# First edge pass of a graph network: both rank lookups ahead of the spread, messages in parts, fills in the next pass

## The edit

- The two PSUM tiles `cum` and `found` become `pair[0]` and `pair[1]`: each half h has its counts and then its lookups in `pair[h]`, and TensorE's counts of a block wait until VectorE has read the last block's lookups of that half.
- TensorE does both lookups of block b ahead of the spread of block b-2, and the totals of b between parts 2 and 3 of that spread.
- VectorE's `messages` is split into `open_grid`, seven parts and `close_grid`; the ranks of block b are taken ahead of part 3 and its places ahead of part 5.
- The sync queue's stage waits for the one-hots of the last block in place of its lookups.
- The fills of `scan_d` and `drel_d` move from the first pass to `layer0_rest`, one pair behind each load of rows.

The diff, with little context around each piece:

```diff
@@ -251,8 +251,7 @@
         deg_w = [sb(f"deg_w{j}", [1, W]) for j in range(3)]
-        cum = ps("cum", [P, 2, 512])
-        found = ps("found", [P, 2, 512])
+        pair = [ps(f"pair{h}", [P, 2, 512]) for h in range(2)]
         win = ps("win", [P, 512])[:, 0:W]
@@ -262,7 +261,6 @@
         lo_in = sem("lo_in")
-        cleared = sem("scan_cleared")
         grid_in = [sem(f"grid_in{j}") for j in range(3)]
@@ -274,9 +272,6 @@
         sv = a["pay_d"][z.grid_rows:z.grid_rows + z.sec_rows, :].rearrange("(b p r) w -> b p (r w)", p=P, r=NR * SC)
-        zv = a["scan_d"].rearrange("(b r) w -> b (r w)", b=NBK)
-        fz = a["none"]
-        dv = a["drel_d"][NBK:NR * NBK].rearrange("(b r) p s -> b (r p s)", b=NBK)
         fg = a["fill"][0:z.cells, :].rearrange("(l s) w -> l (s w)", l=P)
@@ -299,7 +294,7 @@
                 def stage(b, i, j):
-                    wait(sp, found_ready, b * 2)
+                    wait(sp, lo_hot_ready, b)
                     sp.sem_inc(starts, 1)
@@ -308,16 +303,12 @@
                     sp.dma_start(sv[at(b)].rearrange("b p w -> (b p) w"), fs).then_inc(filled[j], 16)
-                    sp.dma_start(zv[at(b)], fz).then_inc(cleared, 16)
-                    sp.dma_start(dv[at(b)], a["far"]).then_inc(cleared, 16)
                     two_back(load_grid, b, i, j)
 
                 over_thirds(sp, NBK, stage)
                 load_grid(NBK - 2, NBK // 3 - 1, 1)
                 load_grid(NBK - 1, NBK // 3 - 1, 2)
-                sp.dma_start(a["drel_d"][NR * NBK].rearrange("p s -> (p s)"), a["far"][0, 0:P * NT]).then_inc(cleared, 16)
                 sp.wait_ge(starts, 5 * NBK)
-                sp.wait_ge(cleared, NBK * 32 + 16)
 
@@ -377,7 +368,7 @@
                         sc.activation(upto[:, h * HC:(h + 1) * HC, :].rearrange("p (q c) s -> p q (c s)", q=2),
-                                      cum[:, :, 0:BK * NT], ACT.Copy).then_inc(upto_ready, 1)
+                                      pair[h][:, :, 0:BK * NT], ACT.Copy).then_inc(upto_ready, 1)
                     two_back(mark, b, i, j)
@@ -398,11 +389,11 @@
                     for h in range(2):
-                        wait(pe, upto_ready, b * 2 + h)
+                        wait(pe, found_read, (b - 1) * 2 + (h + 1))
                         for q in range(2):
                             for c in range(BK):
                                 e = h * HC + q * BK + c
-                                last = mm(cum[:, q, c * NT:BK * NT].rearrange("p (n s) -> p n s", s=NT), hot_lo[:, e, :],
+                                last = mm(pair[h][:, q, c * NT:BK * NT].rearrange("p (n s) -> p n s", s=NT), hot_lo[:, e, :],
                                           hot_hi[:, e, :].unsqueeze(1).to_broadcast([P, BK - c, NT]),
@@ -412,13 +403,12 @@
                     pe.wait_ge(upto_ready, b * 2 + (h + 1))
-                    wait(pe, found_read, b * 2 + h)
                     for q in range(2):
                         for c in range(BK):
                             e = h * HC + q * BK + c
                             before = [t * BK + BK - 1 for t in range(h * 2 + q)]
                             for n, t in enumerate(before + [e]):
-                                last = mm(found[:, q, c * NT:(c + 1) * NT], lo_hot[:, e * P:(e + 1) * P], upto[:, t, :],
+                                last = mm(pair[h][:, q, c * NT:(c + 1) * NT], lo_hot[:, e * P:(e + 1) * P], upto[:, t, :],
                                           start=(n == 0), stop=(n == len(before)))
@@ -427,28 +417,31 @@
 
-                def spread(b, i, j):
-                    wait(pe, deg_ready, b)
-                    for u in range(NS):
-                        pe.wait_ge(val_ready, b * NS + (u + 1))
-                        for s in range(SUB):
-                            ends = dict(start=(u == 0 and s == 0), stop=(u == NS - 1 and s == SUB - 1))
-                            mm(win[:, :], val[u % 2][:, s, :], onehot[u % 2][:, s, :], **ends)
-                        pe.wait_ge(hot16_ready, b * NS + (u + 1))
-                        mm(deg[:, :], ones16[:, :], hot16[u % 2][:, 0:512], start=(u == 0), stop=False)
-                        mm(deg[:, 0:SUB * W - 512], ones16[:, :], hot16[u % 2][:, 512:SUB * W], start=False,
-                           stop=(u == NS - 1)).then_inc(sub_done, 1)
+                def spread(b, u):
+                    if u == 0:
+                        wait(pe, deg_ready, b)
+                    pe.wait_ge(val_ready, b * NS + (u + 1))
+                    for s in range(SUB):
+                        mm(win[:, :], val[u % 2][:, s, :], onehot[u % 2][:, s, :], start=(u == 0 and s == 0),
+                           stop=(u == NS - 1 and s == SUB - 1))
+                    pe.wait_ge(hot16_ready, b * NS + (u + 1))
+                    mm(deg[:, :], ones16[:, :], hot16[u % 2][:, 0:512], start=(u == 0), stop=False)
+                    mm(deg[:, 0:SUB * W - 512], ones16[:, :], hot16[u % 2][:, 512:SUB * W], start=False,
+                       stop=(u == NS - 1)).then_inc(sub_done, 1)
 
                 def stage(b, i, j):
                     counts(b)
                     lookups(b, 0)
-                    two_back(spread, b, i, j)
                     lookups(b, 1)
-                    totals(b)
+                    for u in range(NS):
+                        if u == 3:
+                            totals(b)
+                        two_back(lambda b, i, j: spread(b, u), b, i, j)
 
                 over_thirds(pe, NBK, stage)
-                spread(NBK - 2, NBK // 3 - 1, 1)
-                spread(NBK - 1, NBK // 3 - 1, 2)
+                for b in (NBK - 2, NBK - 1):
+                    for u in range(NS):
+                        spread(b, u)
                 mm(cnt[:, :], zero[:, :], zero[:, 0:NT], start=False, stop=True).then_inc(cnt_done, 1)
@@ -471,11 +464,11 @@
 
-                def ranks(b, i, j):
+                def ranks(b):
                     for h in range(2):
                         part = slice(h * HC, (h + 1) * HC)
                         dve.wait_ge(found_ready, b * 2 + (h + 1))
-                        v.tensor_tensor(prod[:, :, :].rearrange("p (q c) s -> p q (c s)", q=2), found[:, :, 0:BK * NT],
+                        v.tensor_tensor(prod[:, :, :].rearrange("p (q c) s -> p q (c s)", q=2), pair[h][:, :, 0:BK * NT],
                                         hot_hi[:, part, :].rearrange("p (q c) s -> p q (c s)", q=2),
@@ -485,6 +478,8 @@
                     v.tensor_scalar(sec[:, :], prim[:, :], -1.0, 1.0, ALU.mult, ALU.add).then_inc(sec_ready, 1)
+
+                def places(b, i, j):
                     dve.wait_ge(tot_ready, b + 1)
@@ -508,8 +503,7 @@
 
-                def messages(b, i, j):
-                    base = dve.value_load(k.base_i[0:1, at(b)], min_val=0, max_val=z.n)
+                def open_grid(b, i, j):
                     dve.wait_ge(grid_in[j], i * 16 + 16)
@@ -522,17 +516,21 @@
                     v.tensor_tensor(k.cnt_grid[:, :], k.cnt_grid[:, :], held[:, :], ALU.add)
-                    for u in range(NS):
-                        s = slice(u * SUB, (u + 1) * SUB)
-                        wait(dve, sub_done, b * NS + (u - 1))
-                        v.tensor_tensor(onehot[u % 2][:, :, :], k.iota[:, :].unsqueeze(1).to_broadcast([P, SUB, W]),
-                                        drel[j][:, s].unsqueeze(2).to_broadcast([P, SUB, W]), ALU.is_equal)
-                        x = k.x[:, u * SUB * D:(u + 1) * SUB * D].rearrange("p (t d) -> p t d", d=D)
-                        v.tensor_tensor(val[u % 2][:, :, 0:D], x, grid[j][:, s, AT_LOW:AT_LOW + 1].to_broadcast([P, SUB, D]),
-                                        ALU.mult)
-                        v.tensor_tensor(val[u % 2][:, :, D:2 * D], x,
-                                        grid[j][:, s, AT_HIGH:AT_HIGH + 1].to_broadcast([P, SUB, D]), ALU.mult)
-                        dve.drain().then_inc(val_ready, 1)
+
+                def messages(b, i, j, u):
+                    s = slice(u * SUB, (u + 1) * SUB)
+                    wait(dve, sub_done, b * NS + (u - 1))
+                    v.tensor_tensor(onehot[u % 2][:, :, :], k.iota[:, :].unsqueeze(1).to_broadcast([P, SUB, W]),
+                                    drel[j][:, s].unsqueeze(2).to_broadcast([P, SUB, W]), ALU.is_equal)
+                    x = k.x[:, u * SUB * D:(u + 1) * SUB * D].rearrange("p (t d) -> p t d", d=D)
+                    v.tensor_tensor(val[u % 2][:, :, 0:D], x, grid[j][:, s, AT_LOW:AT_LOW + 1].to_broadcast([P, SUB, D]),
+                                    ALU.mult)
+                    v.tensor_tensor(val[u % 2][:, :, D:2 * D], x,
+                                    grid[j][:, s, AT_HIGH:AT_HIGH + 1].to_broadcast([P, SUB, D]), ALU.mult)
+                    dve.drain().then_inc(val_ready, 1)
+
+                def close_grid(b, i, j):
+                    base = dve.value_load(k.base_i[0:1, at(b)], min_val=0, max_val=z.n)
```

(26 more changed lines are left out.)

## The computation

```python
src = jnp.concatenate([_s, _d, _loop]); dst = jnp.concatenate([_d, _s, _loop])
_o = jnp.argsort(dst, stable=True); src = src[_o]; dst = dst[_o]
...
# layer 0
h_low = relu(segment_sum(w_low[:, None] * (x @ W_low)[src], dst))
h_high = relu(segment_sum(w_high[:, None] * (x @ W_high)[src], dst))
h_mlp = relu(x @ W_mlp)
att = softmax(sigmoid(concat([h_low @ av_low, h_high @ av_high, h_mlp @ av_mlp])) @ att_vec / 3.0)
out = 3.0 * (att[:, 0:1] * h_low + att[:, 1:2] * h_high + att[:, 2:3] * h_mlp)
...
# layer 1, by src
seg_sum, seg_max, cnt = segment_sum(edge_attr, src), segment_max(edge_attr, src), segment_sum(1, src)
h = relu(concat([seg_sum, seg_max, seg_sum / max(cnt, 1), u[batch]]) @ W1 + b1) @ W2 + b2
...
# layers 2 and 3: segment sums over dst of Gaussian-weighted rows, and of an MLP's messages into a GRU
```

## The kernel as it stood

| | |
|---|---|
| time, median of 3 | 8961.05 us (8957.91 to 8966.51) |
| profiled execution | 8959.58 us, span 8957.9 us |
| PE, PEld busy | 61%, 53% |
| DVE, ACT, POOL busy | 58%, 19%, 63% |
| mean granted TensorE clock | 0.776 |
| first pass | about 0 to 3220 us: POOL 8 tenths, DVE 5, PE 4 |
| second pass (`layer0_rest`) | about 3235 to 4080 us |

### Its profile

One profiled execution on the slowest core, in us unless ns is written; L12 is line 12 of the kernel. 1 busy time (PEld: TensorE's weight loads), 2 busy tenths in 40 slices (PEclk: granted clock), 3 DMA queues, 4 the chain that ended last, 5 costly groups with the idle time before them and its releaser, 6 DMA issues. The chain is left out here.

```text
span 8957.9 us, 151290 instructions
## 1 busy us (share of the span) xinstructions
PE 5450.2 (61%) x55385; PEld 4760.5 (53%) x55386; DVE 5169.1 (58%) x8377; ACT 1719.7 (19%) x2817; POOL 5675.5 (63%) x5108
## 2 busy tenths in 40 slices
PE   3444444444444423333466535999986888888887
PEld 2333333333333323333455525999985777777776
DVE  5555555555555544444455556666665666666664
ACT  0111111111111100112111311000002444444443
POOL 4777877877877847871466633555532666666661
PEclk8777777776776766665677757999986999999996
DMA  3222222222222201111110211111111111111110
GB/s 118 105 97 91 101 91 100 101 86 105 101 86 105 82 23 34 33 34 31 47 26 25 80 48 25 27 26 26 27 16 54 50 50 50 50 50 50 50 49 11
DMA packets 315432, 529.19 MB, mean 59 GB/s; under 512 B 154649, under 2 KB 246640, under 8 KB 305008
## 3 DMA queue, kind: packets, MB, share of 16 engines
q1 hardware_dynamic: 166202, 394.33, 13.0%
q0 software_dynamic: 141056, 124.52, 6.5%
q10 hardware_dynamic: 7698, 3.40, 0.2%
HBM read 447.82 MB, written 215.61 MB: 74 GB/s over the span
## 5 line engine op out<-in xcount | busy, mean ns | idle before, releaser
L344 POOL DMA_INDIRECT pay_d<-row,place x1632 | 1859.9, 1140 | 716.1 <-issue 715.8
L436 PE MATMUL win<-onehot,val 128*128 128x128 f32 x4998 | 741.1, 306 | 904.7 <-DVEq L535 896.5
L436 PEld LDWEIGHTS win<-onehot,val 128*128 128x128 f32 x4998 | 667.8, 214 | 1064.1 <-DVEq L535 961.6
L2034 POOL DMA_INDIRECT m_from_src<-from_src_d,m_row x510 | 651.2, 1277 | 707.9 <-issue 384.7
L1644 POOL DMA_INDIRECT g_x<-xg_d,g_row x510 | 666.2, 1306 | 572.3 <-PE g_win L1664 340.8
L1664 PE MATMUL g_win<-g_hot,y_part 128*128 128x128 bf16 x14994 | 852.4, 220 | 140.3 <-DVE g_hot L1689 100.2
L1664 PEld LDWEIGHTS g_win<-g_hot,y_part 128*128 128x128 bf16 x14994 | 846.8, 98 | 145.6 <-DVE g_hot L1689 100.4
L658 POOL DMA_INDIRECT r_x<-in_x,r_row x510 | 613.0, 1202 | 232.1 <-issue 154.8
L2037 POOL DMA_INDIRECT m_from_dst<-from_dst_d,m_row x510 | 622.8, 1221 | 155.6 <-issue 155.3
L1075 POOL DMA_INDIRECT sorted_d<-s_row,s_place x510 | 503.9, 988 | 320.0 <-DVE s_place L1169 175.4
L2081 PE MATMUL m_win<-m_spread,m_hid 128*64 128x128 f32 x4998 | 620.8, 276 | 5.3 <-ACT m_hid L2146 5.3
(11 more groups left out here) (396 smaller groups left out, 12234.9 us busy)
## 6 DMA issues: line engine op xcount, KB each, us to landing
scan_d<-in_none SPq DMA_DIRECT2D x51, 1034.2 KB, 11.2
lo_row<-lo_d SPq DMA_DIRECT2D x51, 1024.0 KB, 4.8
m_grid<-pay_d SPq DMA_DIRECT2D x52, 882.0 KB, 5.1
pay_d<-in_fill SPq DMA_DIRECT2D x51, 882.0 KB
grid<-pay_d SPq DMA_DIRECT2D x51, 882.0 KB, 4.5
pay_d<-in_fill SPq DMA_DIRECT2D x51, 720.0 KB
row<-in_pay SPq DMA_DIRECT2D x51, 576.0 KB
pay_d<-row,place POOLq DMA_INDIRECT x1632
```

The lines of the kernel that those rows point to most:

```text
L344: pool.indirect_dma_start(a["pay_d"][:, :], bass.IndirectOffsetOnAxis(ap=place[j][:, c:c + 1], axis=0), row[j][:, c, :], None).then_inc(ro ...
L436: mm(win[:, :], val[u % 2][:, s, :], onehot[u % 2][:, s, :], **ends)
L2034: pool.indirect_dma_start(ps_x[j][:, c, :], None, a["from_src_d"][:, :], bass.IndirectOffsetOnAxis(ap=row[j][:, c, AT_SRC:AT_SRC + 1].bitc ...
```

## Timing with the edit

The kernel now needs 0.67% more time.

The kernel after takes 9024.37 us (9017.71 to 9029.80) where before takes 8962.21 us in the same comparison: a ratio of 1.0067, 95% interval 1.0056 to 1.0078, so 62 us or 0.7% slower. The profiled execution has a span of 9018.9 us.

What follows compares the result with a forecast made beforehand. The prediction took GpSimd to bound the first pass, where most of the change acts. It added 5 us for alignment and 2 us, from 0 to 5 for the fills, to 8961: 8968 us, range 8900 to 9025 us.

Steps and rivals of the forecast that it cites:

- GpSimd bounds the first pass: First pass over the 51 blocks: GpSimd sets the pace at 61.5 us a block, with nothing waited for.
- places ready earlier earn nothing: First pass: places already come almost 25 us before their first scatter, so bringing them earlier removes 0 us.
- +5 us on the new alignment: First pass: three of seven message parts move from beside GpSimd's opening scatters to beside its additions, +0.1 us a block.
- 0 to 5 us on the fills in the second pass: Second pass, sync queue: a scan_d fill, landed in 11.2 us, fits between two row loads, adding 0 to 5 us.
- reads a gather there as 1.5 us: Second pass: GpSimd's ten gathers of a block take 10 x 1.5 us, again with mostly issue time before them.
- the sum, 8961 + 5 + 2 us: Whole kernel: 8961 us plus 5 for the first pass's alignment and 2 more gives 8968 us.
- The strongest way in which the forecast might be wrong: GpSimd's additions cost one more microsecond a block and fills hold up second-pass row loads: about 9020 us; slower had 0.31.

## Looking back

### Why the time went up, and what the forecast missed

The main cause of the 62 us is the position of unchanged code. The rewrite made TensorE's program three instructions shorter in the first pass, and so moved the loop of the layer 3 edge pass (the fourth layer's) by three: from a place just behind a boundary of the instruction fetch, where a new packet of instructions begins, to one where its first instruction is the last of a block of 256. At each of the loop's 16 jumps back TensorE now stands for 6.3 us on average, with nothing that the profile shows to release it, where it stood for 3.1 us, then put down to a wait for VectorE; in total that is 50.8 us more. The edge pass went from 1913.3 to 1967.9 us. With two or three instructions of waits that are already met put ahead of TensorE's first matmul, the pass took 1915.7 and 1915.9 us and the kernel 8970.0 and 8968.9 us instead of 9024.4; and the old kernel, with nothing changed but a redundant wait taken out, which made it five instructions shorter, took 9016.0 us.

That the position costs the time is shown by these runs. Why it does is a reading that fits them: the jump back needs a block of which only one to three instructions are left to execute, and then at once the next one, so that two fetches come one behind the other. With 233 instructions put ahead of everything the second one is seen by itself: TensorE stops for 1.04 us behind the 24th instruction of the loop, 256 places further on than the boundary at 5647, and the pass takes 1966.3 us.

Point by point:

- The forecast said that GpSimd bounds the first pass and that places ready earlier earn nothing. That was right: they come 34.6 us ahead instead of 24.7 us, and the scatters' stretch is 3105.2 us instead of 3106.0 us.
- It put +5 us on the new alignment between VectorE's and GpSimd's instructions. The net was right, since it is about nothing, and the direction within it wrong: between 1000 and 3000 us the scatters got 74.4 us dearer and the additions 73.0 us cheaper. Message parts moved off the additions, not onto them: between 1500 and 2100 us the timelines have 46.2 us of VectorE's `onehot` and `val` operations beside additions before, and 22.8 us after.
- It put 0 to 5 us on the fills in the second pass. (It reads a gather there as 1.5 us; by its rows it is 1.20 us and 0.46 us of idle time before it. Nothing rests on it.) The second pass ended 0.7 us later than before. With the fills alone put back into the first pass it ended 3.0 us sooner than after, and the kernel took 9013.7 us, 10.7 us less; most of that shows only in later passes and isn't explained. The main cause it isn't.
- The step that failed is the sum, 8961 + 5 + 2 us. It counted the passes that the diff touches and took it for granted that the others keep their time. The missing term is 54.6 us, in layer 3's edge pass, which begins some 2800 us after the last changed pass has ended. The measured 9024 us stands at the very edge of the range (9025 us), so that it lies inside is luck: the missing term just fits into the room that the range left for other causes. The forecast gave slower 0.31, less than same (0.37) and faster (0.32), and the measured interval, 1.0056 to 1.0078, is clear of 1.
- The strongest way in which the forecast might be wrong was put at about 9020 us, from dearer additions and late row loads. The size was met and both reasons were wrong: the additions became cheaper, and the second pass ended 0.7 us later.
- What stays open: some 7 us that are left with the two or three instructions put back (ratios 1.0013 and 1.0015, both intervals from 1.0003). In the traces these two kernels are 6 to 11 us behind at the end of the second pass, 4083.1 and 4088.2 us against 4077.4, while the kernel after itself is only 0.7 us behind. No run separates it.
- How much room a loop needs ahead of the boundary depends on what it executes there. With 203 instructions put ahead of everything, the layer 3 loop began 54 instructions ahead of the boundary and lost nothing (1916.3 us), while the layer 2 loop, 39 ahead, lost 39.5 us. The rows suggest why, though no run was made for it: in the second stalls the next block was there 1.6 to 2.2 us after TensorE had resumed, the layer 2 loop ran through the matmuls among its 39 in 1.06 us in one turn, and the layer 3 loop waits 1.34 us for ScalarE among its 54 and reaches the boundary no sooner than 2.9 us after it resumed:

```profile
7243.74 0.56 PE L2075 MATMUL m_turn_ps<-m_ident_b,m_hot 128*128 128x128 bf16 x7 [2.69 <-DVE acc L2279]
...
7245.86 0.59 PE L2075 MATMUL m_turn_ps<-m_ident_b,m_hot 128*128 128x128 bf16 x7 [1.34 <-ACT m_ea_t L2160]
...
7246.68 1.06 PE L2086 MATMUL m_pre<-m_w_four,m_ea_t 128*128 128x256 f32 x2
```

### What to carry to other kernels

Cut the comparison of two traces by passes before you explain a difference: if a pass is slower whose code is the same, look at the head of its loop for idle time on "issue", once a turn, and count the instruction packets of a turn. When a loop's body is long enough to be fetched anew every turn, its time can depend on how many instructions stand ahead of it on that engine; try the change again with a few waits that are already met ahead of everything before you judge it, because the position can outweigh the change. Work that is ready in time for the engine that sets the pace earns nothing by being ready earlier.

### What the runs showed of the hardware

- The jump back of a loop of 1940 instructions on TensorE, the one of the layer 2 edge pass, costs a stall of 2.5 us on average (40.1 us in 16 jumps), and a second one follows where few instructions are left to the next boundary: 1.97 us after two weight loads and one matmul, 0.77 us after 17 weight loads and 16 matmuls. Over its 17 turns this pass took 1169.7, 1209.2 and 1228.3 us with no boundary near, 39 and 9 instructions ahead.
- The second stall comes with a lower granted clock of TensorE for a while (in some turns of the kernel before the first stall alone does: 0.91 over 5970 to 5988 us, in a pass with a mean of 0.99). Right behind a second stall of 0.77 us it was 0.54 over 3 us, where it had been 1.00 ahead of the jump back (5916 to 5924 us of that trace); over the pass it went from 0.99 to 0.97 and the busy time from 1125.2 to 1151.8 us, which is more than the stalls themselves (11.3 us). In the layer 3 edge pass, with 233 instructions put ahead, 16.9 us of stalls came with 36.7 us of longer busy time.
- The boundary is sharp: two instructions of position decide over 50 us (with the layer 3 loop's start at place 5646 of TensorE's instructions slow, at 5648 fast). The number of instruction packets a turn is no measure of the loss: 12 in the kernel after (1967.9 us), but 142 packets between 7000 and 8500 us, 11 a turn, with 233 instructions put ahead of everything (1966.3 us).
- The Trainium skill, page "Advanced Engine Details and Errata", section "ISA Cache", gives TensorE 128 KB in lines of 256 instructions; by an estimate from these figures that is 2048 instructions and would hold the 1869 of the layer 3 loop, while the same list also says that there are only two lines. The traces show 11 packets of 16.4 KB in every turn over all engines, and the loops of the other four, 44 to 239 instructions long, touch eight blocks at most: TensorE's loop is fetched again, at least in part.
- `hot_lo` (4.42 and 4.55 us on VectorE in the rows) holds GpSimd for its whole length, whether in a scatter (4.77 us, before) or in an addition (4.86 us, after). Between 1500 and 2100 us both kernels have both: it runs beside scatters for 33.1 and 34.7 us and beside additions for 9.7 and 9.4 us.
